# Attention scores from unsplit fp32 q and k instead of three products of their splits

## The diff under test

The scores are taken by one fp32 matmul for each of the four products, from q_bd and k_bd themselves. The buffers q_hi, q_lo, k_hi and k_lo go, and with them ScalarE's copies, GpSimd's subtractions (and the one of VectorE for the first tile) and their semaphores. The scores now wait for the copies that fill q_bd and k_bd.

```diff
@@ GpSimd @@
-            def q_lo_part(g, j):
-
-                wait(pool, "q_hi_done", 2 * g + j + 1)
-                pool.tensor_tensor(pair(q_lo, j), pair(q_bd, j), pair(q_hi, j).bitcast(F32),
-                                   ALU.subtract).then_inc(m["q_lo_done"], 1)
-
-            def k_lo_part(g, j):
-                wait(pool, "k_hi_done", 2 * g + j + 1)
-                pool.tensor_tensor(pair(k_lo, j), pair(k_bd, j), pair(k_hi, j).bitcast(F32),
-                                   ALU.subtract).then_inc(m["k_lo_done"], 1)
...
                 inverse_deviation("rstdw", 2 * s, STW)
                 gate(tile_no(s, 2), 2)
-                q_lo_part(s + 1, 0)
-                k_lo_part(s + 1, 0)
                 gate(tile_no(s + 1, 0), 0)
...
                 last_v_part(s + 1, "rstdw", 2 * s + 2)
-                q_lo_part(s + 1, 1)
-                k_lo_part(s + 1, 1)
@@ ScalarE @@
-            def q_hi_part(g, j):
-
-                wait(act, "q_taken", 2 * (g + 1))
-                copy(pair(q_hi, j), pair(q_bd, j)).then_inc(m["q_hi_done"], 1)
-
-            def k_hi_part(g, j):
-                wait(act, "k_taken", 4 * (g + 1))
-                copy(pair(k_hi, j), pair(k_bd, j)).then_inc(m["k_hi_done"], 1)
...
             take_q(0)
-            q_hi_part(0, 0)
             take_k(0)
-            k_hi_part(0, 0)
             gate_exp(1, 0)
             norm2_rest(1, 2)
             take_v(0)
             second_v_part(0)
-            q_hi_part(0, 1)
-            k_hi_part(0, 1)
...
                 gate_exp(tile_no(s, 2), 2)
-                q_hi_part(s + 1, 0)
                 take_k(s + 1)
                 norm2_hi(tile_no(s + 1, 0), 0)
-                k_hi_part(s + 1, 0)
                 take_v(s + 1)
...
                 second_v_part(s + 1)
-                q_hi_part(s + 1, 1)
-                k_hi_part(s + 1, 1)
@@ VectorE @@
-            dve.wait_ge(m["k_hi_done"], 1)
-            dve.tensor_tensor(pair(k_lo, 0), pair(k_bd, 0), pair(k_hi, 0).bitcast(F32),
-                              ALU.subtract).then_inc(m["k_lo0_done"], 1)
             v_minus_first(0)
@@ TensorE @@
             def scores(s, j):
                 t = 2 * s + j
-                wait(pe, "q_lo_done", t + 1)
-                if first(t):
-                    wait(pe, "k_lo0_done", 1)
-                wait(pe, "k_lo_done", t)
+                wait(pe, "q_taken", 2 * (s + 1))
+                wait(pe, "k_taken", 4 * (s + 1))
                 wait(pe, "pT_lo_done", t)
                 for b in range(2):
                     for c in range(KD):
-                        q = [part[:, c, 2 * j + b].rearrange("p h q -> p (h q)") for part in (q_hi, q_lo)]
-                        k = [part[:, c, 2 * j + b].rearrange("p h k -> p (h k)") for part in (k_hi, k_lo)]
-                        i = split_product(SP_[:, b, D * c:D * (c + 1)], [(q, k)])
+                        i = pe.matmul(SP_[:, b, D * c:D * (c + 1)],
+                                      q_bd[:, c, 2 * j + b].rearrange("p h q -> p (h q)"),
+                                      k_bd[:, c, 2 * j + b].rearrange("p h k -> p (h k)"),
+                                      start=True, stop=True)
                     i.then_inc(m["score_done"], 1)
```

More of the change, by code:

```diff
@@ L104, in fusion_kernel @@
         k_bd = sb("k_bd", [P, KD, GB, 4, WIN])
[L105 to L108, removed]
         v_bd = [sb(f"v_bd{n}", [P, 2 * 8, 2, 32], BF16) for n in range(3)]
@@ L162, in fusion_kernel @@
             norm1_ready x1T_done x1_hi_done x1_lo_done norm2_ready x2T_done x2_hi_done x2_lo_done
-            q_done q_taken q_hi_done q_lo_done k_done k_taken k_hi_done k_lo0_done k_lo_done
+            q_done q_taken k_done k_taken
             v_done v1_taken vr_ready v2_ready v3_ready
@@ L201, in fusion_kernel @@
         BATCH = (0, 2, 5, RT + 1)
-        def pair(buf, j):
-            return buf[:, :, 2 * j:2 * j + 2].rearrange("p c b h n -> p c (b h n)")
         def bank_part(e, c):
@@ L392, in _ @@
             split_experts(3)
-            q_lo_part(0, 0)
             inverse_deviation_rest(1)
@@ L397, in _ @@
             last_v_part(0, "rstdr", 2)
-            q_lo_part(0, 1)
-            k_lo_part(0, 1)
             def superstep(s):
```

## The program it belongs to

```
h = tokenise(x)                     # 36 patches of 768 features -> 256, class token, positions
h = concatenate([h, txt])           # 32 x 114 x 256
# windowed attention on the first 64 tokens of each image, 16 heads of 16
q, k, v = proj(win, Wq), proj(win, Wk), proj(win, Wv)
scores = einsum('bnqhd,bnkhd->bnhqk', q, k) / sqrt(dh)
attn   = softmax(scores)
h = h + einsum('bnwd,de->bnwe', einsum('bnhqk,bnkhd->bnqhd', attn, v), Wo)
# mixture of experts on every token: 8 experts of 256x256, top 2 weighted
h = h + einsum('ne,ned->nd', w_full, einsum('nc,edc->ned', layernorm(h), expert_w))
```

## Where the time went without the edit

| | before |
|---|---|
| time, median of 3 runs | 347.43 us (347.11 to 347.8) |
| profiled execution, its span | 345.9 us |
| TensorE busy | 326.5 us (94%) |
| VectorE busy | 260.4 us (75%) |
| ScalarE busy | 226.1 us (65%) |
| GpSimd busy | 181.7 us (53%) |
| share of TensorE in the chain that ended last | 88% |
| TensorE's waits with a releaser, together | 15.7 us, 7.1 of them for the first load |

### Profiler output for the unedited kernel

One profiled execution on the slowest core, in us unless ns is written; L12 is line 12 of the kernel. 1 busy time (PEld: TensorE's weight loads), 2 busy tenths in 40 slices (PEclk: granted clock), 3 DMA queues, 4 the chain that ended last, 5 costly groups with the idle time before them and its releaser, 6 DMA issues.

```text
span 345.9 us, 7908 instructions
## 1 busy us (share of the span) xinstructions
PE 326.5 (94%) x2502; PEld 285.0 (82%) x2502; DVE 260.4 (75%) x665; ACT 226.1 (65%) x783; POOL 181.7 (53%) x372
## 2 busy tenths in 40 slices
PE   1669899999999999999999999999999999999995
PEld 1448878988998889888889898988898898887874
DVE  4476888877878686869686968686868778788775
ACT  1556768865697669765986499739974897672100
POOL 5477760797147914692368317750866066634140
PEclk9959999999999999999999999999999999999999
DMA  7960200001000100020001000200000000000000
GB/s 239 404 219 2 63 22 1 17 15 54 16 17 14 52 15 12 3 66 15 0 15 66 15 0 15 64 17 0 15 15 0 15 15 17 15 19 16 17 15 23
DMA packets 9168, 14.05 MB, mean 41 GB/s; under 512 B 1108, under 2 KB 6484, under 8 KB 8970
## 3 DMA queue, kind: packets, MB, share of 16 engines
q1 hardware_dynamic: 8432, 12.95, 11.1%
q10 hardware_dynamic: 720, 0.91, 0.8%
HBM read 10.11 MB, written 3.74 MB: 40 GB/s over the span
## 4 chain that ended last, share of the span: by engine, by line
PE 88%; ACT 3%; DVE 3%; POOL 2%; DMA 2%; issue 1%; SPq 0%; DVEq 0%; POOLq 0%
PE expert_bank L930 45%; PE proj_bank L930 10%; PE proj_bank L964 7%; PE score_bank L930 6%; PE value_bank L1030 5%; PE score_bank L1019 4%; PE small_bank L930 3%; PE small_bank L947 3%; PE norm_t_bank L936 2%; DMA wlin<-wlinT 2%; ACT prob L470 1%; PE small_bank L1038 1%; PE norm_t_bank L979 1%; PE small_bank L972 1%; DVE v_rest L749 1%; ACT v_bd L437 1%
## 5 line engine op out<-in xcount | busy, mean ns | idle before, releaser
L930 PE MATMUL expert_bank<-e_hi,x_hi 128*128 128x512 f32 x232 | 99.6, 429 | 1.5 <-DVE e_lo L793 1.5
L930 PE MATMUL expert_bank<-e_hi,x_lo 128*128 128x512 f32 x232 | 92.2, 398 | 0.0
L930 PE MATMUL expert_bank<-e_lo,x_hi 128*128 128x512 f32 x232 | 92.0, 397 | 0.0
L470 ACT ACTIVATE prob<-score_bank,neg_max 128x64 f32<-128x64 f32 x256 | 76.4, 352 | 4.7 <-DVE neg_max L707 4.6
L670 DVE SCALAR_TENSOR_TENSOR win<-expert_bank,wfull,win 128x256 f32 (+1 forms) x128 | 61.5, 480 | 9.8 <-PE expert_bank L930 3.5
L470 ACT ACTIVATION_READ_ACCUMULATOR prob<-score_bank,neg_max 128x1 f32 x256 | 63.0, 246 | 0.0
L670 DVE SCALAR_TENSOR_TENSOR rst<-expert_bank,wfull,rst 128x256 f32<-128x256 f32 (+1 forms) x104 | 49.6, 477 | 16.3 <-PE expert_bank L930 13.0
L309 POOL TENSOR_TENSOR ve<-mv,eps_col 128x1 f32<-128x1 f32 x32 | 7.2, 223 | 94.9 <-DVE mv L640 94.9
L930 PEld LDWEIGHTS expert_bank<-e_hi,x_lo 128*128 128x128 f32 x232 | 44.0, 189 | 10.7
L930 PEld LDWEIGHTS expert_bank<-e_hi,x_hi 128*128 128x128 f32 x232 | 44.1, 190 | 9.9 <-DVE e_lo L793 1.9
L930 PEld LDWEIGHTS expert_bank<-e_lo,x_hi 128*128 128x128 f32 x232 | 44.3, 191 | 5.9
(11 more groups left out here) (102 smaller groups left out, 794.9 us busy)
## 6 DMA issues: line engine op xcount, KB each, us to landing
xg<-xT SPq DMA_DIRECT2D x8, 432.0 KB, 3.2
e_raw<-expT SPq DMA_DIRECT2D x4, 512.0 KB, 7.9
out_win<-win SPq DMA_DIRECT2D x16, 128.0 KB, 1.7
out_rest<-rst SPq DMA_DIRECT2D x12, 128.0 KB, 1.7
rst<-rest SPq DMA_DIRECT2D x1, 1280.0 KB, 11.4
wlin<-wlinT SPq DMA_DIRECT2D x2, 384.0 KB, 6.9
win<-txt_win SPq DMA_DIRECT2D x2, 378.0 KB
w_raw<-wqkvo ACTq DMA_DIRECT2D x1, 512.0 KB, 7.7
```

Source lines behind the costliest of these rows:

```text
L470: i = act.activation(prob[:, c, b], SP_[:, b, WIN * c:WIN * (c + 1)], ACT.Exp, bias=neg_max[:, b, c:c + 1], accum_out=ssum[:, c, b:b + 1])
L930: i = pe.matmul(out, lhs, rhs, start=(n == 1), stop=(n == 3 * len(terms)))
```

## A guess before measuring

TensorE, without gaps in the middle stretch, was taken to set the time; +4.6 us for scores less 0.6 us of waits gave +4.0 us, so 351.4 us, range 350.2 to 352.8.

## Measured

Change in run time: +1.1%.

The kernel takes 351.76 us (median; 350.57 to 353.29) against 347.62 us before, taken beside it: a ratio of 1.011, 95% interval 1.0083 to 1.0138. It is slower by about 1%: 4.1 us by the medians and 2.9 to 4.8 us by the interval. A second series gave 350.79 against 347.62 us, a ratio of 1.0099 (1.0077 to 1.0122); so the medians of the two series put the change at 3.2 to 4.1 us, their intervals at 2.7 to 4.8 us.

What follows compares the result with a forecast made beforehand.

Steps and rivals of the forecast that it cites:

- fifteen tiles of scores: Scores on TensorE: fifteen of sixteen tiles each pay 0.31 us more for four unsplit fp32 products, +4.6 us.
- one wait: First superstep, near 50 us: TensorE's 0.52 us wait at the end of ScalarE's chain should go, -0.5 us.
- near the end: End of the kernel: waits there may shrink by 0.1 us.
- The price read from another stage: Patch embedding's 0.245 us per unsplit product of 144 columns, scaled to 256: 0.436 us, so 1.74 us a tile.
- the overhead of the split ones: Scores: if unsplit products carry the split scores' overhead (0.119 us for 256 columns), nearer 0.4 us more a tile.
- the embedding's time held a fixed part: Scores: if the embedding's 2.94 us hold a fixed part, the added cost is nearer 0.26 us a tile.
- The first tile: First tile: the 1.02 us wait for k_lo goes, but the embedding behind still needs v_rest; net 0.
- Work off the path: Work leaving ScalarE, VectorE and GpSimd counts only where TensorE waits for it: -0.5 us in the first superstep.
- The strongest rival: Scores: each unsplit record costs 0.119 us like a split one, 0.95 us a tile, kernel about 340 us; faster given 0.04.

## Review

### Why the prediction was right

The kernel was forecast at 351.4 us, between 350.2 and 352.8; it took 351.76 us, and 350.79 us in a second series, against 347.62 us before in both. The forecast's sum was +4.6 us for fifteen tiles of scores, -0.5 us for one wait and -0.1 us near the end, +4.0 us; the traces have +4.5 us (fifteen times 0.30), -0.75 us and nothing, +3.8 us behind the start. Each term came out within 0.25 us, so the sum is not right by errors that cancel; that the first series gave 4.1 us and the second 3.2 is scatter that no term covers.

**The main cause** of the slowdown is TensorE's own time for the scores: 1.73 us a tile for four unsplit fp32 products against 1.43 us for the twelve fp32r matmuls of the splits, on an engine that has no gap in the middle of the kernel (40.00 us busy of the 40 from 140 to 180 us, before and after). Twelve tiles in the six middle supersteps made these 3.65 us longer (215.75 to 219.40 us), 0.30 us each. With the matmuls alone exchanged, and all splits still made, the kernel took 351.74 us; with each unsplit product taken twice, 377.92 us, and every set of scores showed 1.72 to 1.73 us more. An instruction count would have said the contrary: 128 matmul records for the scores instead of 192.

**The price read from another stage** was the step that carried the forecast. The patch embedding was the one product that the kernel already took in unsplit fp32 on 128 by 128 weights; 2.94 us for 12 products of 144 columns, scaled by columns, gave 1.74 us a tile, and 1.73 was measured. Neither doubt came true: that an unsplit product would carry the overhead of the split ones (then 0.4 us a tile more), and that the embedding's time held a fixed part (then 0.26). Its records stand 2.94 / 24 = 0.123 us apart for 144 columns, those of the scores 0.216 us for 256, which is 0.85 and 0.84 ns a column. The Trainium skill, "FP8 and Floating Point Precision", section TensorE Precision Notes, says that true fp32 takes four passes through the array. By that and the 1.43 us of three passes a tile would take 4/3 x 1.43 = 1.91 us, an estimate; the trace shows 1.73. The direction agrees, the size does not: the factor is 1.21, not 1.33, and the measurement decides. The trace shows no passes; it shows two records a product, 1.73 / 8 = 0.216 us each, against 1.43 / 12 = 0.119 us for an fp32r record of the same columns.

**The first tile was said to pay nothing**, since its wait of 1.02 us for k_lo would go and the embedding behind it would still stand for v_rest, which VectorE's subtraction for the split of v writes. So it was: 0.79 us of idle time now lie behind the scores, and from ScalarE's first copy of v to the embedding it is 2.71 us (2.70 before). With the wait for k_lo kept and only the matmuls exchanged it is 3.00 us.

**Work off the path was said to be worth 0.5 us**, a wait of TensorE for ScalarE at 50 us in the first superstep. With three fp32r matmuls a product as before and the split work gone (the lo parts of q and k left out), the kernel took 347.15 against 347.62 us, ratio 0.9988 (0.9977 to 0.9999), though ScalarE and GpSimd lost 80 us of busy time between them; six supersteps took 215.74 us, before 215.75. In the changed kernel the first superstep came out at -0.45 us with the +0.30 us of its second tile in it, so the gain there was 0.75 us in that trace; with the split work alone gone it was 0.67 us. The wait was under-priced by about 0.2 us in the traces; the times can't tell 0.5 from 0.7.

**Off by a little:** near the end 0.1 us of waits was to vanish; there TensorE's waits for VectorE stayed (0.4 us for cT_lo, 0.3 us for pT_lo, the lo parts of the transposed context and probabilities, in both traces), and the last two tiles cost their 0.60 us.

**What was not forecast** is the scatter of the start. The clock, at 1.2 GHz after a stretch in which TensorE mostly waited, rose between 26 and 28 us in the trace before and between 24 and 26 us in the one after, so that the same matmuls took 13.55 us before and 12.14 us after. The changed kernel, though 0.48 us later ahead of them, began its first superstep's embedding 0.92 us earlier. The kernel before took 346.76 to 347.54 us in the five runs of the second series at a mean clock of 0.99 and 347.50 to 348.61 in the eight at 0.983 to 0.985. That says nothing of the change. Nor does it account for the 1 us between the two series of the changed kernel: in each of them one run had a mean clock of 0.99 (350.57 and 350.36 us) and three 0.984 or 0.985 (351.46 to 353.29, and 350.74 to 351.22 us). That gap stays open, and with it where between 3.2 and 4.1 us the cost lies. The Trainium skill, "TensorE: Matmul & The Clock Gate", Part 1, also has the cold stretch at a kernel's start vary from run to run. The runs agree: thirteen runs of the kernel before had mean clocks from 0.983 to 0.990.

**The strongest rival**, a record of an unsplit product at the price of a split one (340 us), fell with 0.216 us a record. Open is why, with the splits still made but unread, the six middle supersteps took 218.88 us and not the 219.40 of the changed kernel. Single supersteps came out 0.1 us shorter there, and also in a second trace of the changed kernel (one of six) and with the products taken twice, where no splits are made (five of six), so it is not the splits' doing.

### What to carry to other kernels

Where one engine is gapless through the middle of a kernel, price a change by that engine alone, from a stage that already does the new operation, scaled by columns, not by the count of instructions; here it gave 0.31 us a tile and 0.30 was measured. Work taken from engines off the path pays only where the bounding engine was seen waiting for it: 80 us of busy time were worth 0.5 us by the times, 0.7 us by the traces. A wait that goes is no gain either until the next thing waited for is looked up: 1.02 us ahead of the scores became 0.79 us behind them.

### What the runs showed of the hardware

- An unsplit fp32 product of 128 by 128 weights and 256 columns took 0.43 us at a granted clock of 1.00, three fp32r matmuls 0.36 us. The first is only 1.21 times the second. The two records of a product were 0.216 us apart, less than twice the 0.119 us of an fp32r record of the same columns. With 144 columns they were 0.123 us apart, the same per column.
- The pace of the fp32r records was the same whether the three matmuls of a product read different buffers (1.43 us for 12) or all from one pair of buffers (1.43 us).
- In two traces in which TensorE had the same matmuls up to there, the clock came back to 2.4 GHz in different stretches (26 to 28 us, 24 to 26 us), and the same matmuls took 13.55 us in the one and 12.14 us in the other.
